# Four weight streams, float32 expert weights gathered with a cast, and DRAM casts moved into the attention

**Trace summary.** How to read it: one execution, slowest core, us unless ns; L and a number is a source line. 1 busy time by engine, 2 the same in 40 slices (tenths; PEclk the granted TensorE clock), 3 DMA queues, 4 the chain that set the end, 5 groups by cost and what they waited for, 6 DMA issues and landing times.

```text
span 3764.7 us, 52031 instructions; the slowest of 8 cores (3708.4 to 3764.7 us)
## 1 busy us (share of the span) xinstructions
PE 2337.4 (62%) x17734; PEld 1347.4 (36%) x17734; DVE 1381.0 (37%) x1952; ACT 977.2 (26%) x1685; POOL 1133.1 (30%) x1095
## 2 busy tenths in 40 slices
PE   1666668397666566660017975766897798899200
PEld 0333333144444344440002433333554455555100
DVE  2223531012232223335872244542332233333567
ACT  0220221013333333330001233222343343344000
POOL 1000000003444444445740000002443344444576
PEclk9878889799888888885559986888999999999655
DMA  9979969997887866668960112005778766666799
GB/s 184 115 96 116 102 77 112 117 112 250 269 259 264 269 208 217 210 224 266 287 200 1 23 34 56 1 5 153 258 254 236 242 240 206 200 221 212 247 314 308
DMA packets 209607, 674.57 MB, mean 179 GB/s; under 512 B 64939, under 2 KB 65515, under 8 KB 188240
## 3 DMA queue, kind: packets, MB, share of 16 engines
q0 software_dynamic: 144672, 445.13, 53.6%
q1 hardware_dynamic: 64688, 226.11, 16.2%
HBM read 858.40 MB, written 284.16 MB: 303 GB/s over the span
## 4 chain that ended last, share of the span: by engine, by line
PE 44%; DMA 31%; issue 10%; DVE 7%; ACT 3%; POOL 3%; another core or an unknown queue 1%; DVEq 0%; ACTq 0%; SPq 0%; POOLq 0%
PE p L475 40%; DMA arena<-wbf,widx 19%; DMA arena<-y_dram,sidx 6%; PE p L489 4%; DMA arena<-sw 3%; POOL arena L450 2%; DVE st L807 2%; DVE x_sb L971 1%; DMA u_dram<-arena 1%; DMA sb_sb<-sb 1%; POOL arena L427 1%; ACT arena L739 1%; DVE arena L938 1%; DMA arena<-u_dram,tidx 1%
## 5 line engine op out<-in xcount | busy, mean ns | idle before, releaser
L475 PE MATMUL p<-arena 128*128 128x128 bf16 (+5 forms) x10392 | 1380.7, 290 | 650.9 <-DMA arena<-wbf,widx 248.0
L475 PEld LDWEIGHTS p<-arena 128*128 128x128 bf16 (+2 forms) x10392 | 792.7, 103 | 1235.9 <-issue 855.8
L962 DVE COPY arena<-p 128x512 f32<-128x512 f32 x764 | 493.9, 685 | 955.8 <-PE p L475 828.0
L489 PE MATMUL p<-cbf_sb,arena 128*128 128x128 bf16 x3440 | 302.8, 239 | 466.4 <-DVE arena L831 397.1
L439 POOL DMA_INDIRECT arena<-wbf,widx x382 | 378.8, 992 | 606.7 <-PE p L475 338.3
L427 POOL DMA_INDIRECT arena<-u_dram,tidx x382 | 382.3, 1001 | 553.7 <-PE p L489 472.7
L475 PE MATMUL p<-uT,arena 128*128 128x512 bf16 x2048 | 491.7, 395 | 26.6 <-DMA arena<-sw 24.2
L739 ACT ACTIVATE arena<-p,b1sel 128x128 bf16<-128x128 f32 x764 | 239.0, 364 | 991.4 <-PE p L475 941.3
L953 DVE SCALAR_TENSOR_TENSOR x_sb<-p,x_sb 128x512 f32<-128x512 f32 x256 | 176.3, 691 | 809.5 <-PE p L475 776.0
L489 PEld LDWEIGHTS p<-cbf_sb,arena 128*128 128x128 bf16 x3440 | 242.8, 108 | 482.1 <-issue 481.9
L731 ACT COPY arena<-p 128x1024 bf16<-128x1024 bf16 x382 | 386.8, 1012 | 79.6 <-PE p L489 73.7
(11 more groups left out here) (103 smaller groups left out, 699.6 us busy)
## 6 DMA issues: line engine op xcount, KB each, us to landing
y_dram<-arena SPq DMA_DIRECT2D x382, 512.0 KB
wbf<-w POOLq DMA_DIRECT2D x32, 2048.0 KB, 103.5
arena<-sw POOLq DMA_DIRECT2D x32, 1024.0 KB, 15.9
x_sb<-x SPq DMA_DIRECT2D x4, 2048.0 KB, 46.6
u_dram<-arena SPq DMA_DIRECT2D x32, 256.0 KB, 2.1
out<-x_sb SPq DMA_DIRECT2D x16, 512.0 KB, 8.1
arena<-u_dram,tidx POOLq DMA_INDIRECT x382
arena<-wbf,widx POOLq DMA_INDIRECT x382
```

The source lines that it names most:

```text
L475: return e.matmul(out=out, lhsT=lhsT, rhs=rhs, start=start, stop=stop, skip_group_check=True)
L489: ins = e.transpose(out=dst[:, dk * 128:dk * 128 + 128], in_=src[:, dk * n:dk * n + n], identity=idn)
L962: e.tensor_copy(out=yt[n % 3][:, dc * 512:dc * 512 + 512], in_=p01[:, dc * 512:dc * 512 + 512]).then_inc(dve_y, 1)
```

**Timings so far.**

| What | Value |
|---|---|
| time, median of 3 runs (lowest to highest) | 3779.43 us (3734.42 to 3892.09) |
| the profiled execution, its own time | 3766.28 us |
| span of its slowest core (8 cores: 3708.4 to 3764.7 us) | 3764.7 us |
| TensorE busy | 2337.4 us, 62% |
| VectorE busy | 1381.0 us, 37% |
| ScalarE busy | 977.2 us, 26% |
| GpSimd busy | 1133.1 us, 30% |
| software DMA queue, share of 16 engines | 445.13 MB, 53.6% |
| hardware DMA queue, share of 16 engines | 226.11 MB, 16.2% |
| HBM over the span | 858.40 MB read, 284.16 MB written |
| chain that ended last | PE 44%, DMA 31%, issue 10%, DVE 7% |

**Computes.**

```python
x = x + 0.5 * ffn(layernorm(x), ...)     # the first FFN, f = 0
x = x + attn(layernorm(x), ...)
x = x + 0.5 * ffn(layernorm(x), ...)     # the second FFN, f = 1, same weights

def ffn(xf):                              # E=64 experts, K=8, D=1024, H=256
    probs = softmax(xf @ router_w + router_b)
    tw, ti = top_k(probs, K);  tw = tw / sum(tw)
    routed = sum over e of cw[e] * (silu(xf @ w1[e] + b1[e]) @ w2[e] + b2[e])
    shared = sum over 2 of (silu(xf @ sw1 + sb1) @ sw2 + sb2)   # width 2048 each
    return routed + shared

def attn(h):                              # 64 landmarks of 32 tokens each
    q, k, v = softmax(h @ Wq + bq), softmax(h @ Wk + bk), h @ Wv + bv
    kl = mean of k over each landmark
    return (q @ kl.T) @ ((kl @ k.T) @ (k * v))
```

**Patch.** Four streams instead of three (a fourth 8 KB buffer per partition; `yt` goes from three buffers to two, and `cwT` shares its place with another tile). `w1` and `w2` come as one float32 tensor `w`; the first FFN gathers its rows directly, with the cast to bf16 on the way, and no longer waits for the DRAM casts, which only the second FFN reads. Of the 32 casts 3 stand at the start, 5 behind a shared block, 24 in four places of the attention. Shared blocks are loaded in quarters, at most two quarters behind a unit. In both FFNs the last 48 shared units stand between the combine's items; in the first, those that routing leaves and the tail doesn't take stand between the tiles. WK and WV move from the middle of the first FFN's tiles into its combine.

```diff
-NST = 3
+NST = 4
-CASTS_AFTER = {5: 2, 7: 6, 9: 2, 11: 6, 13: 2, 15: 5}
+CASTS_AFTER = {7: 5}
...
+def sw(*blocks):
+    return [("SW", gb, q) for gb in blocks for q in range(4)]
...
             if gb < 16 * (u[1] + 1):
-                plan.append(("SW", gb))
-                for _ in range(CASTS_AFTER.get(gb, 0)):
-                    plan.append(casts.pop(0))
+                pending.extend(sw(gb))
+        for it in pending[:2]:
+            plan.append(it)
+            if it[2] == 3:
+                cast(CASTS_AFTER.get(it[1], 0))
+        del pending[:2]
+
+    def cast(n):
+        plan.extend(casts[:n])
+        del casts[:n]
...
-        if f == 0:
-            for u in rest:
-                unit(u)
-            rest = []
-        assert not casts
+        if f == 1:
+            assert not casts
...
+        last = rest[-48:] if f in (0, 1) else []
+        rest = rest[:len(rest) - len(last)]
...
-            if f == 0 and s == NTL // 2:
-                plan.append(("WK",))
-                plan.append(("WV",))
...
                 if n + NCG < 128:
                     plan.append(("CG", f, n + NCG))
+                if n % 2 == 1 and last:
+                    unit(last.pop(0))
+            if f == 0 and g == 2:
+                plan.append(("WK",))
+                plan.append(("WV",))
...
     def attention():
+        cast(6)
...
         plan.append(("WQ",))
+        cast(6)
...
         plan.append(("MIDE",))
-        plan.extend(("SW", gb) for gb in range(16, 18))
+        plan.extend(sw(16, 17))
+        cast(6)
...
-        plan.extend(("SW", gb) for gb in range(18, 20))
+        plan.extend(sw(18, 19))
+        cast(6)
...
-    plan.extend(casts[:9])
-    del casts[:9]
+    cast(3)
...
-    ws = [view(WSO, 8192), view(SMO, 8192), view(SWO + 32768, 8192)]
+    ws = [view(o, 8192) for o in (WSO, W1O, SWO + 32768, UBO)]
-    yt = [view(YO + 4096 * i, 4096, F32) for i in range(3)]
+    yt = [view(YO + 4096 * i, 4096, F32) for i in range(2)]
...
-                    e.dma_start(out=r3(swt[s], 1024), in_=r3(sw_in[b, :, :], 1024)).then_inc(d_sw[s], 16)
+                    e.dma_start(out=swt[s][:, q * 1024:q * 1024 + 1024], in_=sw_in[b, :, q * 1024:q * 1024 + 1024]).then_inc(d_sw[s], 16)
...
-                    r, h = (it[1] // 2) * 512, it[1] % 2
-                    e.dma_start(out=wbf[r:r + 512, h * 2048:h * 2048 + 2048],
-                                in_=(w2_in if h else w1_in)[r:r + 512, :]).then_inc(d_cast, 16)
+                    r = it[1] * 256
+                    e.dma_start(out=wbf[r:r + 256, :], in_=w_in[r:r + 256, :]).then_inc(d_cast, 16)
...
-                        e.wait_ge(d_cast, 16 * 32)
+                        if f == 1:
+                            e.wait_ge(d_cast, 16 * 32)
...
-                    e.indirect_dma_start(out=ws[j % NST], out_offset=None, in_=wbf,
+                    e.indirect_dma_start(out=ws[j % NST], out_offset=None, in_=wbf if f == 1 else w_in,
```

More of the change, by code:

```diff
@@ L31 @@
 SKIP = 100000.0
-WSO, XGO, XTO, HTO, MO, CWTO = 0, 8192, 14336, 18432, 19456, 21504
-SWO, HO, YO, SMO, UBO, ARENA = 25600, 66560, 74752, 87040, 91136, 97280
+WSO, XGO, XTO, HTO, MO, CWTO = 0, 8192, 14336, 18432, 19456, 19456
+SWO, HO, YO, W1O, SMO, UBO, ARENA = 23552, 64512, 72704, 80896, 84992, 89088, 97280
 RTO = 10240
@@ L74, in frees @@
     return [c * 4 + 2, c * 4 + 3] if u[4:] == (3, 1) else []
+def sw(*blocks):
+    return [("SW", gb, q) for gb in blocks for q in range(4)]
 def make_plan():
-    plan = []
+    plan, pending = [], []
     casts = [("CAST", i) for i in range(32)]
@@ L124, in ffn @@
             plan.append(("UG", f, j + 3))
+        last = rest[-48:] if f in (0, 1) else []
+        rest = rest[:len(rest) - len(last)]
         n, done = len(rest), 0
+        steps = NTL
         for s in range(NTL):
@@ L131, in ffn @@
                     plan.append(("UG", f, s + 5))
-            while done < n * (s + 1) // NTL:
+            while done < min(n, n * (s + 1) // steps):
                 unit(rest[done])
@@ L183, in attention @@
                     plan.append(("TOP", 1, g))
-        plan.extend(("SW", gb) for gb in range(18, 20))
+        plan.extend(sw(18, 19))
+        cast(6)
     plan.append(("LOAD",))
-    plan.extend(("SW", gb) for gb in range(NSW))
+    plan.extend(sw(*range(NSW)))
     plan.append(("XIN",))
-    plan.extend(casts[:9])
-    del casts[:9]
+    cast(3)
     ffn(0)
@@ L208, in build_nc @@
     rb_in = din("rb", (1, E))
-    w1_in = din("w1", (E * 128, NDK * H))
-    w2_in = din("w2", (E * 128, 2 * D))
+    w_in = din("w", (E * 128, NDK * H + 2 * D))
     b1_in = din("b1", (E, H))
@@ L310, in build_nc @@
     d_w = [sem(f"d_w{i}") for i in range(NST)]
-    d_y = [sem(f"d_y{i}") for i in range(3)]
+    d_y = [sem(f"d_y{i}") for i in range(2)]
     d_cg = [sem(f"d_cg{k}") for k in range(NCG)]
@@ L378, in _ @@
                     r = TILE_OF[it[2]] * 128
-                    e.dma_start(out=y_dram[r:r + 128, :], in_=yt[n % 3]).then_inc(d_y[n % 3], 16)
+                    e.dma_start(out=y_dram[r:r + 128, :], in_=yt[n % 2]).then_inc(d_y[n % 2], 16)
                 elif k == "COMB" and it[1] == 1 and it[2] % TOPK == TOPK - 1:
@@ L394, in _ @@
                 elif k == "SW":
-                    gb = it[1]
+                    gb, q = it[1:]
                     f, b = gb // 16, gb % 16
-                    if b >= NSW:
+                    if q > 0:
+                        pass
+                    elif b >= NSW:
                         pb = b - NSW
@@ L420, in _ @@
                         e.wait_ge(dve_tidx, f + 1)
-                        e.wait_ge(dve_ms, 4)
+                        e.wait_ge(dve_ms, 3)
                         for i in range(3):
@@ L445, in _ @@
                         e.wait_ge(pe_m2, 2 * NTL * (f + 1))
-                        for i in range(3):
-                            e.wait_ge(d_y[i], 16 * sum(1 for n in range(NTL * (f + 1)) if n % 3 == i))
+                        for i in range(2):
+                            e.wait_ge(d_y[i], 16 * sum(1 for n in range(NTL * (f + 1)) if n % 2 == i))
                     if c >= NCG:
@@ L556, in _ @@
                         e.wait_ge(act_s1, n - 2)
-                    e.wait_ge(d_sw[sw_slot[gb]], 16 * sw_fill[gb])
+                    e.wait_ge(d_sw[sw_slot[gb]], 64 * sw_fill[gb])
                     w = swt[sw_slot[gb]]
@@ L573, in _ @@
                         e.wait_ge(act_tr, tr["CWT", f, 1])
-                        e.wait_ge(dve_ms, 4)
+                        e.wait_ge(dve_ms, 4 + f)
                         mm(o, cwT[0:66, t * 128:t * 128 + 128], b2x[:, dc * 512:dc * 512 + 512], True, False)
@@ L792, in _ @@
                     e.memset(view(0, 14336), 0.0).then_inc(dve_ms, 1)
-                    e.memset(view(SMO, 8192), 0.0).then_inc(dve_ms, 1)
+                    e.memset(view(W1O, 16384), 0.0).then_inc(dve_ms, 1)
                     e.memset(view(SWO + 32768, 8192), 0.0).then_inc(dve_ms, 1)
-                    e.memset(cwT[64:66, :], 1.0).then_inc(dve_ms, 1)
-                    e.wait_ge(dve_ms, 4)
+                    e.wait_ge(dve_ms, 3)
                 elif k == "LNS":
@@ L911, in _ @@
                     f = it[1]
+                    e.memset(cwT[64:66, :], 1.0).then_inc(dve_ms, 1)
                     e.wait_ge(v_, own)
@@ L957, in _ @@
                     n = f * NTL + j
-                    if n >= 3:
-                        e.wait_ge(d_y[n % 3], 16 * (n // 3))
+                    if n >= 2:
+                        e.wait_ge(d_y[n % 2], 16 * (n // 2))
                     for dc in range(2):
                         e.wait_ge(pe_m2, 2 * n + dc + 1)
-                        e.tensor_copy(out=yt[n % 3][:, dc * 512:dc * 512 + 512], in_=p01[:, dc * 512:dc * 512 + 512]).then_inc(dve_y, 1)
+                        e.tensor_copy(out=yt[n % 2][:, dc * 512:dc * 512 + 512], in_=p01[:, dc * 512:dc * 512 + 512]).then_inc(dve_y, 1)
                 elif k == "COMB":
@@ L1067 @@
         wr=rows(L0_ffn_router_w), rb=f32(L0_ffn_router_b).reshape(1, E),
-        w1=f32(f32(L0_ffn_w1).reshape(E, NDK, 128, H).transpose(0, 2, 1, 3).reshape(E * 128, NDK * H)),
-        w2=f32(f32(L0_ffn_w2).reshape(E, 2, 128, D).transpose(0, 2, 1, 3).reshape(E * 128, 2 * D)),
+        w=f32(np.concatenate([f32(L0_ffn_w1).reshape(E, NDK, 128, H).transpose(0, 2, 1, 3).reshape(E * 128, NDK * H),
+                              f32(L0_ffn_w2).reshape(E, 2, 128, D).transpose(0, 2, 1, 3).reshape(E * 128, 2 * D)], axis=1)),
         b1=f32(L0_ffn_b1),
```

**Predicted.** DMA (casts, shared loads) was taken to bound the first stage, transfers the changed first routed stage. Minus 395, plus 105, plus 30, plus 25, minus 70 make minus 305 on 3779 us: 3475 us, range 3370 to 3610.

**After the run.** Change in run time: -4.8%.

The changed kernel takes 3621.39 us in the median of four runs (3562.15 to 3678.82). The ratio to the kernel before is 0.9516, with a 95% interval of 0.9405 to 0.9627: faster by about 5%. The median holds two runs in which a die had a lower TensorE clock; the ratio and, unless it is said, all times from here on leave such runs out, and 3562 and 3565 us remain, with 3576 us of a fifth run. Stages are read on core 1, which in the kernel before had a span of 3747.5 us and in this execution was the slowest. Where core 1 isn't typical of the eight, their mean is given beside it.

The account below looks back on a forecast made before the run.

Parts of the forecast that it names:

- Moving the casts: First stage: 8 casts and 128 units left there, so the routed stage starts when routing ends, about 480 us.
- The start of the tiles: End of the first stage: first routed stage can start at about 480 us, minus 395 us.
- The first tiles: First routed stage: transfers become the limit with float32 weights and shared loads; about 940 us, plus 105.
- The fourth stream: First routed stage: takes some of the 127.9 us that TensorE waits for weights.
- Attention and second routing: Attention: 24 casts, 625 us altogether, just fill its duration at DMA share 0.10; plus 25 us of overflow.
- The first combine: First FFN's combine, at 0.91 DMA, takes WK and WV too: plus 30 us.
- The second tiles: Second routed stage: loses 48 units to its combine and some weight waits; minus 70 us.
- The sum: Whole kernel: all terms together give minus 305 us on 3779.
- The strongest way to no gain: Casts move only the first stage's rate: gathers add 340 us, attention overflows by 100; about 3785 us, no own chance given.

Follow-up runs that it names:

- another kernel with the same plan up to there: Changed kernel with the second FFN's last 48 shared units put back between its tiles, none in its combine: 3619.08 us, ratio 0.9566 (0.9524 to 0.9607).

**Why the prediction was right in its direction and too hopeful in its size.**

**The main cause.** The kernel is faster by 5% (ratio 0.9516, 0.9405 to 0.9627) because tiles and shared units now share their time and four streams of weight buffers, instead of three, cover the weights' gathers. Each of the two carries the gain: with three streams (and the third output buffer) put back the ratio was 0.9938 (0.9874 to 1.0002), and with the first FFN's shared units alone put back ahead of its tiles 0.9992 (0.9949 to 1.0035). The losses overlap, so they can't be added as shares: with three streams TensorE waited 324.4 us for float32 weights in the first tiles instead of 137.1, and an early start needs TensorE to be free. Moving the casts, by which the prediction argued most, is worth only some 45 to 55 us of about 190: with all casts in front and the bf16 gather back, the kernel took 3638 us, against 3580 to 3583 us changed and 3743 to 3794 before, on the same chip. Loading shared blocks in quarters and the new place of K's and V's weights were not tried by themselves.

**The start of the tiles: right.** The prediction had the first tiles start at about 480 us, minus 395 us. On core 1 they start at 486 instead of 865, minus 379. The reason given, that the front was bound by casts, holds only together with the moved units: with these back and the casts gone, TensorE held the first tile until 731 us; with the casts back and the units moved, the first gather came at 845 us.

**The first tiles: the work priced right, the stage too short.** The prediction added 195 us of DMA time for float32 weights and 50 us for shared loads to 618 us, which is 863 us, and took the stage to grow by 105 us, to 940. It grew by 134 us on core 1 (868 to 1002) and by 165 us in the mean of the eight cores (837 to 1002). The work was priced well: a DMA share of 0.87 over 1002 us is 872 us, and the float32 gather costs 194 us in the mean (808 us with bf16, all other parts of the stage as changed), or 193 us in the second FFN's tiles, where it was tried alone (830 to 1023). Mis-sized was how busy the stage keeps the DMA engines: 863 of 940 us is a share of 0.92, and 0.87 was measured. TensorE still waits 137.1 us for weights, and 80.5 us for VectorE, which waits for one of only two output buffers to be written to DRAM, a term that the sum left out. How much of the missing time each of them makes is not shown. The fourth stream was priced at a part of 127.9 us of waits. That price was too low, since with float32 and three streams the waits are 324.4 us and the stage takes 1091 us.

**Attention and second routing: the step that failed.** The prediction summed the time of 24 casts, about 625 us, found that it fits the attention's idle DMA engines, and charged only an overflow of 25 us. Measured on core 1: 604 us became 717, plus 113; a kernel without any DRAM casts took 610. In the mean of the cores it is 605, 693 (plus 88) and 606; another kernel with the same plan up to there took 713. Full DMA time was not the price: the DMA share is 0.82 in the attention and 0.47 in the routing. The casts stand in the way of small writes that TensorE needs soon: in this stretch 256 KB of normalized tokens land after a median of 39.8 us and up to 110.8 us, against 2.0 and 2.8 without casts. TensorE's wait for the normalization is 151.5 us instead of 41.0, which is about the whole loss, and two of the waits for a write, 42.7 and 38.7 us, stand whole in the chain that ended last. The Trainium skill says, in "DMA: Bandwidth & Descriptors", section "Queues, rings and completion order", that each DMA engine takes turns between the queue rows with work, a whole packet at a time. The trace agrees in so far as the writes, which have the hardware queue to themselves in this stretch, were slowed and not shut out; it doesn't show the turns, and 110.8 us shows that taking turns is no bound one can plan with.

**The first combine: plus 33 instead of plus 30** in the mean of the cores (253 to 286), plus 51 on core 1. K's and V's weights and 48 units share a stage at a DMA share of 0.93. With the units back in front it is 280 us on core 1 instead of 297, but a run with the same plan up to there took 283, so the units' part is not clear of the scatter, and the rest was not separated.

**The second tiles: minus 100 instead of minus 70** in the mean (930 to 830), minus 92 on core 1. The waits for weights fell from 110.2 to 12.9 us on core 1. The 48 units moved to the tail are a small part, about as the prediction priced them (115 us for 192 makes 29 for 48): without the tail these tiles took 855 us instead of 830.

**The sum.** Predicted minus 305, measured minus 190 us in the mean of the cores (minus 166 on core 1). Of the 115 us between them, 63 are attention and routing, 60 the first tiles, 17 the start, 4 the two combines, and 30 go the other way in the second tiles. So two terms were too low by 60 us each, and the range of 3370 to 3610 us held with the help of a third that erred the other way. The runs of 3562 to 3576 us lie 87 to 101 us above the 3475 us named; the median of all four, 3621, lies above the range, and the ratio times 3779 us is 3596. The strongest way to no gain that the prediction named, casts that move only the first stage's rate, had the float32 gathers lengthen the first tiles by 340 us; the stage grew by 165 us in the mean, and the gather cost 194 in it. Its overflow of 100 us in the attention was close to what the casts cost there, 87 us in the mean and 107 on core 1.

**What to carry to other kernels.**

Work moved into a stage whose DMA engines are idle is not free when that stage writes small buffers that are waited for: look for those writes and their number of buffers first, and price the move by how long one waits behind the large transfers. Before a gather is made heavier, count how many tiles pass between a buffer's release and its next use; one more stream was worth about 4% of the time here (ratio 0.9938 without it, 0.9497 with it), while moving the casts, which lets the tiles start 359 us earlier, was worth some 1.5% after what it cost elsewhere. And a stage that ends earlier only pays if the engine that comes next is free: take the other work out of its way in the same change. Read a stage on all cores before a term of a sum is judged: on core 1 alone the first tiles would seem to have missed by 29 us, and in the mean of the cores it is 60.

**What was not expected of the hardware.**

A 256 KB write that lands in 2.0 us took 39.8 us in the median and up to 110.8 us beside casting DRAM transfers, though nothing else was on its queue. Giving weights as float32 to be cast in the gather cost the same in two very different stages, 194 and 193 us for 191 tiles in the mean of the cores, with the DMA engines of core 1 busy for 0.86 to 0.87 of the time in both.
